# Codebook quantisation on one core: the lowest four steps of four weight tiles summed on TensorE instead of copied under masks

## The diff under test

For tiles 0 to 3, VectorE compares the normalised weight with the four lowest thresholds and writes masks of 0 and 1 in bf16. The rises between neighbouring values are split into three bf16 parts, and GpSimd puts each on a diagonal of 128 x 128. TensorE sums diagonal times mask in PSUM, 24 matmuls of 512 columns a tile, and ScalarE reads the sum with the lowest value as bias into w_q. The masked copies of these tiles start at piece 5. Tiles 4 to 7 are picked as before. w_q has four places for the first four tiles in place of two. The turns of x and of the weight, the splits, the deltas, the copies out of PSUM and the stores stand in another order.

```diff
@@ -56,6 +56,8 @@
     KH = C // 2
     STD = 2
     FIXED = 8
+    SUMMED = 4
+    SUMMED_TILES = 4
     SG = NG - RES - STD
     assert 1 << LEVELS == NCB == P and I == O and SG % 2 == 0 and O == 2 * H
 
@@ -88,8 +90,10 @@
         w_lo = at("w_lo", [P, 2, 2, KH, H], 32, F32R)
         x_hi = [at(f"x_hi{r}", [P, C, GR], 64 + 16 * r, F32R) for r in range(RES)]
         x_lo = [at(f"x_lo{r}", [P, C, GR], 72 + 16 * r, F32R) for r in range(RES)]
+        step_mask = [at(f"step_mask{i}", [P, SUMMED, I], kb, BF16) for i, kb in enumerate((8, 40))]
+        step_w = at("step_w", [P, 3, SUMMED, P], 24, BF16)
         w_raw = at("w_raw", [P, 3, I], 128)
-        w_q = at("w_q", [P, 2, I], 140)
+        w_q = [at(f"w_q{i}", [P, I], kb) for i, kb in enumerate((140, 144, 56, 60))]
         w_eff = at("w_eff", [P, C, Q, 32], 148)
         mask = at("mask", [P, 4, I], 152, BF16)
         delta = [at(f"delta{i}", [P, I], kb) for i, kb in enumerate((160, 164, 196))]
@@ -231,6 +240,10 @@
         c11, c12 = y_out[:, 0, 0:H], y_out[:, 0, H:O]
         c21, c22 = y_out[:, 1, 0:H], y_out[:, 1, H:O]
 
+        def q_of(t):
+
+            return w_q[t] if t < 4 else w_q[t % 2]
+
         def turned_x(g):
             return x_t1[:] if g == 1 else x_t[:]
 
@@ -239,12 +252,19 @@
             return w_eff[:, c0:c0 + P // 32, a], ident[:].rearrange("p (c i) -> p c i", i=32)
 
         def whole(t):
-            parts = [w.rearrange("p (a c i) -> p a c i", a=Q, c=C) for w in (w_q[:, t % 2], delta[t % 3][:])]
+            parts = [w.rearrange("p (a c i) -> p a c i", a=Q, c=C) for w in (q_of(t)[:], delta[t % 3][:])]
             return w_eff[:].rearrange("p c a i -> p a c i"), *parts
 
         def scaled(t):
             sc = scale[:, t * GROUPS:(t + 1) * GROUPS].unsqueeze(2).broadcast_to([P, GROUPS, GSIZE])
-            return w_q[:, t % 2].rearrange("p (g n) -> p g n", g=GROUPS), sc
+            return q_of(t)[:].rearrange("p (g n) -> p g n", g=GROUPS), sc
+
+        def summed_pieces(t):
+            return SUMMED if t < SUMMED_TILES else 0
+
+        def copied(t):
+
+            return FIXED * t - SUMMED * min(t, SUMMED_TILES)
 
         def rest(more, t, k):
 
@@ -295,10 +315,10 @@
             load_early(3)
             load_w(4)
             load_w(5)
+            store_units(0, 3)
             load_w(6)
-            store_units(0, 4)
+            store_units(3, 7)
             load_w(7)
-            store_units(4, 7)
             store_units(7, 16)
             sp.wait_ge(delta_made, OT)
             next_x(RES)
@@ -366,6 +386,18 @@
             then(pool.tensor_tensor(s_k[:], s_k[:], s_k1[:], ALU.subtract))
             pool.tensor_scalar(s_p1[:], s_k1[:], 127.0, 8388608.0, ALU.add, ALU.mult).then_inc(powers_made, 1)
             pool.tensor_scalar(s_p2[:], s_k[:], 127.0, 8388608.0, ALU.add, ALU.mult).then_inc(powers_made, 1)
+
+            pool.wait_ge(pieces_ready, 1)
+            then(pool.tensor_tensor(rise[:], pieces[:, 1, 1:SUMMED + 1], pieces[:, 1, 0:SUMMED], ALU.subtract))
+            for part in range(2):
+                then(pool.tensor_copy(rise_bf[:, part], rise[:]))
+                then(pool.tensor_tensor(rise[:], rise[:], rise_bf[:, part], ALU.subtract))
+            then(pool.tensor_copy(rise_bf[:, 2], rise[:]))
+            for k in range(SUMMED):
+                pool.tensor_tensor(step_w[:, :, k], ident[:].unsqueeze(1).broadcast_to([P, 3, P]),
+                                   rise_bf[:, :, k:k + 1].broadcast_to([P, 3, P]),
+                                   ALU.mult).then_inc(step_w_ready, 1)
+
             def split_resident(g):
                 pool.wait_ge(xhi_ready, g + 1)
                 pool.tensor_tensor(x_lo[g][:], turned_x(g), x_hi[g][:].bitcast(F32),
@@ -375,7 +407,7 @@
 
                 if t == 0:
                     pool.wait_ge(scale_ready, 1)
-                q, n = w_q[:, t % 2], w_raw[:, t % 3]
+                q, n = q_of(t)[:], w_raw[:, t % 3]
                 wg, sc = scaled(t)
                 pool.wait_ge(picked, t + 1)
                 pool.tensor_tensor(q, q, n, ALU.subtract).then_inc(q_less, 1)
@@ -396,8 +428,8 @@
             split_resident(1)
             for t in range(OT - 1):
                 finish(t)
-                if t in (0, 2):
-                    split_resident(2 + t // 2)
+                if t < 2:
+                    split_resident(2 + t)
 
 
             def sums(n, i):
@@ -524,20 +556,30 @@
                 dve.tensor_tensor(w_cols(w_lo, t), turned_w(), w_cols(w_hi, t).bitcast(F32),
                                   ALU.subtract).then_inc(wlo_ready, 1)
 
+            def steps_of(t):
+
+                if t >= 2:
+                    dve.wait_ge(summed, t - 1)
+                dve.wait_ge(normalized, t + 1)
+                for k in range(SUMMED):
+                    dve.tensor_scalar(step_mask[t % 2][:, k], w_raw[:, t % 3], pieces[:, 0, k + 1:k + 2], 0.0,
+                                      ALU.add, ALU.is_gt).then_inc(step_made, 1)
+
             def pick(t, first, last):
-                q = w_q[:, t % 2]
+                q = q_of(t)[:]
                 for k in range(first, last + 1):
-                    if k == 1:
+                    j = k - summed_pieces(t)
+                    if j == 1:
                         dve.wait_ge(wq_set, t + 1)
                     else:
-                        dve.wait_ge(piece_done, FIXED * t + k - 1)
-                    dve.wait_ge(mask_made, FIXED * t + k)
+                        dve.wait_ge(piece_done, copied(t) + j - 1)
+                    dve.wait_ge(mask_made, copied(t) + j)
                     dve.copy_predicated(q, mask[:, (t + k - 1) % 4].bitcast(U16),
                                         lists[:, NCB + k:NCB + k + 1].broadcast_to([P, I])).then_inc(piece_done, 1)
 
             def pick_rest(t):
-                q = w_q[:, t % 2]
-                dve.wait_ge(piece_done, FIXED * (t + 1))
+                q = q_of(t)[:]
+                dve.wait_ge(piece_done, copied(t + 1))
                 with dve.Fori(0, more) as i:
                     dve.wait_ge(rest_made, rest_masks(more, t, i * 2 + 2))
                     dve.nop(nofuse=True)
@@ -546,30 +588,52 @@
                     dve.copy_predicated(q, mask[:, (t + FIXED) % 4].bitcast(U16),
                                         value[:, 0:1].broadcast_to([P, I])).then_inc(rest_done, 1)
 
-            for t in range(OT):
-                pick(t, 1, 2 if t == 0 else 3)
-                if t in (2, 4, 6):
-                    lo_of_w(t - 2)
-                if t == 0:
-                    prepare_x(0)
-                pick(t, 3 if t == 0 else 4, 4)
+            def rest_of(t):
+                pick_rest(t)
+                dve.wait_ge(rest_done, rest(more, t + 1, 0))
+                dve.nop(nofuse=True).then_inc(picked, 1)
+
+            steps_of(0)
+            prepare_x(0)
+            add_delta(1)
+            normalize(1)
+            steps_of(1)
+            prepare_x(1)
+            prepare_x(2)
+            pick(0, 5, FIXED)
+            rest_of(0)
+            for t in (1, 2, 3):
+                if t == 3:
+                    pick(t, 5, 5)
+                    lo_of_w(1)
+                add_delta(t + 1)
+                normalize(t + 1)
+                if t < 3:
+                    steps_of(t + 1)
+                    pick(t, 5, 5)
+                pick(t, 6, 6)
+                if t == 2:
+                    lo_of_w(0)
+                    prepare_x(3)
+                pick(t, 7, FIXED)
+                rest_of(t)
+            for t in range(SUMMED_TILES, OT):
+                pick(t, 1, 1)
+                if t == 5:
+                    lo_of_w(3)
+                pick(t, 2, 4)
                 if t < OT - 1:
                     add_delta(t + 1)
                     normalize(t + 1)
-                if t == 0:
-                    prepare_x(1)
-                pick(t, 5, FIXED - 1)
-                if t in (2, 4, 6):
-                    lo_of_w(t - 1)
-                pick(t, FIXED, FIXED)
-                if t in (0, 2):
-                    prepare_x(2 + t // 2)
-                pick_rest(t)
-                dve.wait_ge(rest_done, rest(more, t + 1, 0))
-                dve.nop(nofuse=True).then_inc(picked, 1)
+                if t in (4, 6):
+                    lo_of_w(t - 2)
+                pick(t, 5, FIXED)
+                if t == 6:
+                    lo_of_w(5)
+                rest_of(t)
 
             dg, one = diagonal(OT - 1)
-            q, n = w_q[:, (OT - 1) % 2], w_raw[:, (OT - 1) % 3]
+            q, n = q_of(OT - 1)[:], w_raw[:, (OT - 1) % 3]
             wg, sc = scaled(OT - 1)
             dve.wait_ge(picked, OT)
             dve.tensor_tensor(q, q, n, ALU.subtract).then_inc(last_step, 1)
@@ -728,18 +792,24 @@
 
             def start_q(t):
 
-                if t >= 2:
-                    act.wait_ge(q_whole, t - 1)
-                act.copy(w_q[:, t % 2], pieces[:, 1, 0:1].broadcast_to([P, I])).then_inc(wq_set, 1)
```

(104 more changed lines are left out.)

## The program it belongs to

```python
cb = codebook / max(|codebook|)                       # 128 entries, not sorted
scale = exp(scale_log)
lora_delta = lora_B @ lora_A * (32 / 64)
normalized = (weight + lora_delta).reshape(O, I // 128, 128) / scale
idx = searchsorted((cb[:-1] + cb[1:]) * 0.5, normalized, side="left")
w = (cb[idx] - normalized) + normalized
w_eff = (w * scale).reshape(O, I) + lora_delta
out = x + x @ w_eff.T                                 # x is 128 x 64 x 1024, O = I = 1024, rank 64
```

## The kernel as it stood

| what | value |
|---|---|
| time, median of 3 runs | 741.61 us (740.48 to 743.17) |
| profiled execution | 741.31 us, span 739.5 us, granted clock 0.993 |
| PE busy over the span | 674.3 us, 91% |
| VectorE (DVE) busy | 461.5 us, 62% |
| ScalarE (ACT) busy | 264.5 us, 36% |
| GpSimd (POOL) busy | 224.8 us, 30% |
| 36 to 50 us | PE 3.78, DVE 13.65, ACT 13.05, POOL 10.87 us busy |
| 65 to 80 us | PE 8.80, DVE 14.46, ACT 10.31, POOL 5.75 us busy |
| 95 to 110 us | PE 11.85, DVE 11.31, ACT 7.12, POOL 8.21 us busy, granted clock 0.89 |
| 155 to 170 us | PE 15.00, DVE 13.97, ACT 4.85, POOL 2.94 us busy |
| 260 to 740 us | PE 475.73 of 480 us busy |

### Profiler output for the unedited kernel

One profiled execution on the slowest core, in us unless ns is written; L12 is line 12 of the kernel. 1 busy time (PEld: TensorE's weight loads), 2 busy tenths in 40 slices (PEclk: granted clock), 3 DMA queues, 4 the chain that ended last, 5 costly groups with the idle time before them and its releaser, 6 DMA issues.

```text
span 739.5 us, 9624 instructions
## 1 busy us (share of the span) xinstructions
PE 674.3 (91%) x3250; PEld 562.0 (76%) x3250; DVE 461.5 (62%) x497; ACT 264.5 (36%) x336; POOL 224.8 (30%) x165
## 2 busy tenths in 40 slices
PE   3233979898999999999999999999999999999997
PEld 1011968798988888888888888888888888888886
DVE  6999979897962555555555555555555555555542
ACT  2777857863422322222222222222222222222210
POOL 3286755550002222222222222222222222222210
PEclk9999999999999999999999999999999999999999
DMA  9431022170610334444443444434433333333311
GB/s 191 99 79 35 29 58 72 37 161 32 153 56 34 88 113 113 115 113 113 113 113 113 113 113 113 113 113 113 113 113 113 113 105 111 103 113 96 98 57 57
DMA packets 50068, 72.19 MB, mean 98 GB/s; under 512 B 4672, under 2 KB 41664, under 8 KB 50048
## 3 DMA queue, kind: packets, MB, share of 16 engines
q1 hardware_dynamic: 48864, 71.84, 34.8%
q10 hardware_dynamic: 1184, 0.10, 0.2%
HBM read 38.37 MB, written 33.55 MB: 97 GB/s over the span
## 4 chain that ended last, share of the span: by engine, by line
PE 83%; DVE 8%; ACT 3%; issue 2%; DMA 2%; POOL 1%; DVEq 0%; SPq 0%; ACTq 0%
PE acc L913 15%; PE p_delta L953 10%; PE p_delta L952 10%; PE p_delta L954 10%; PE acc L953 6%; PE p_turn L953 6%; PE acc L952 6%; PE p_turn L952 6%; PE acc L954 6%; PE p_turn L954 6%; DVE w_q L535 4%; ACT mask L745 1%; DMA out_dram<-y_out 1%; DVE w_q L546 1%; DMA y_out<-in_condB_codebook_dram 1%
## 5 line engine op out<-in xcount | busy, mean ns | idle before, releaser
L409 POOL TENSOR_TENSOR op_f_s<-op_f_a,op_f_b 128x512 f32<-128x512 f32 x26 | 33.6, 1290 | 407.6 <-DVE op_f_b L634 407.6
L815 ACT CAST op_hi_a<-op_f_a 128x1024 fp32r<-128x1024 f32 x26 | 27.4, 1052 | 273.0 <-DVE op_f_a L634 273.0
L913 PE MATMUL acc<-w_hi,x_hi 128*128 128x256 f32 (+1 forms) x320 | 96.5, 318 | 12.7 <-DVE w_lo L524 9.4
L913 PE MATMUL acc<-w_lo,x_hi 128*128 128x256 f32 (+1 forms) x320 | 94.9, 313 | 0.0
L913 PE MATMUL acc<-w_hi,x_lo 128*128 128x256 f32 (+1 forms) x320 | 94.8, 312 | 0.0
L535 DVE COPY_PREDICATED w_q<-mask,acc 128x1024 f32<-128x1024 uint16 x64 | 84.7, 1324 | 5.3 <-ACT mask L745 2.8
L952 PE MATMUL p_delta<-w_hi,op_hi_a 128*128 128x512 f32 x208 | 80.9, 389 | 0.0
L953 PE MATMUL p_delta<-w_lo,op_hi_a 128*128 128x512 f32 x208 | 80.9, 389 | 0.0
L954 PE MATMUL p_delta<-w_hi,op_lo_a 128*128 128x512 f32 x208 | 80.9, 389 | 0.0
L913 PEld LDWEIGHTS acc<-w_hi,x_hi 128*128 128x128 f32 x320 | 64.0, 200 | 19.9 <-DVE w_lo L524 10.6
L639 DVE TENSOR_TENSOR op_lo_a<-op_f_a,op_hi_a 128x1024 fp32r<-128x1024 f32 x26 | 31.9, 1226 | 65.9 <-POOL op_f_s L415 65.9
(11 more groups left out here) (129 smaller groups left out, 1513.9 us busy)
## 6 DMA issues: line engine op xcount, KB each, us to landing
x_raw<-in_x_dram SPq DMA_DIRECT2D x120, 256.0 KB, 5.4
out_dram<-y_out SPq DMA_DIRECT2D x56, 512.0 KB, 2.7
w_raw<-in_L_cond_weight_dram SPq DMA_DIRECT2D x8, 512.0 KB, 3.9
out_dram<-y_out SPq DMA_DIRECT2D x32, 128.0 KB, 2.2
x_even<-in_x_dram SPq DMA_DIRECT2D x8, 256.0 KB, 7.0
y_out<-in_L_cond_lora_B_dram SPq DMA_DIRECT2D x1, 256.0 KB, 4.9
a_sb<-in_L_cond_lora_A_dram SPq DMA_DIRECT2D x1, 256.0 KB, 6.4
y_out<-in_condB_codebook_dram ACTq DMA_DIRECT2D x1, 64.0 KB, 5.2
```

The lines of the kernel that those rows point to most:

```text
L409: pool.tensor_tensor(s3, a11, s1, ALU.subtract).then_inc(s_made, 1)
L815: act.copy(op_hi[k, i][:], op_f[k, i][:]).then_inc(op_hi_ready, 1)
L913: ins = pe.matmul(dst, xs, ws, start=first, stop=last)
```

## Expected

VectorE was taken to set the pace until the last weight tiles are split, TensorE alone from about 174 us. Terms 8.4 + 3.7 - 1.5 gave about 11 us earlier: 730.5 us, range 723 to 738.5.

## On the chip

Run time went up by 0.84%.

The changed kernel took 747.76 us (747.11 to 748.09, 4 runs) against 742.35 us before in the same series (740.48 to 743.17, 4 runs), a ratio of 1.0084 with a 95% interval of 1.0054 to 1.0113. The span of the profiled execution went from 739.5 to 745.7 us.

What follows compares the result with a forecast made beforehand.

Steps and rivals of the forecast that it cites:

- That estimates a step at 0.8 us, 12.8 us in all.: VectorE's 16 added tensor_scalar steps over 1024 columns: about 0.8 us each, 12.8 us in all.
- 8.4 less: VectorE: 21.2 us of masked copies removed, 12.8 us of steps added, leaving it about 8.4 us less.
- GpSimd's diagonals come while it waits.: GpSimd: its making of the diagonals was claimed to fall in its waiting time; no size given.
- should mostly hide: TensorE's sums, 5.7 to 9.2 us a tile, 23 to 37 us for four, mostly hidden in idle time before 73 us.
- should also remove part of VectorE's 3.7 idle us: VectorE, 95 to 110 us: ScalarE's lighter load, earlier third x turn and stores after load 6 cut 3.7 us idle.
- hand-over between engines: Tiles needing VectorE, TensorE and ScalarE in turn: expected to cost 1 or 2 us.
- Nearly all: Of about 11 us earlier, nearly all reaches the end; TensorE has 10 us idle time and slow stretches to absorb it.
- The way to the other side: Slow TensorE sums delay tile starts and first weight turns; about 12 us loss gives 745 us; slower had chance 0.07.

## Review

### Why the prediction was wrong

**The main cause.** The forecast was about 11 us faster, 730.5 us; the kernel came out slower, 747.76 us against 742.35. The 16 step masks (VectorE's comparisons with the four lowest thresholds, four a tile) took 27.8 us of VectorE's time where 12.8 were priced. The fast form of tensor_scalar, 0.74 us alone, waits for the GpSimd instruction that is running, and GpSimd runs long ones there: one step took 4.67 us beside a 4.50 us split of x. With the same masks made by a comparison with a PSUM operand, 1.22 us each beside any GpSimd work, the kernel took 739.54 us (0.9976 of the kernel before in the same series, where the changed kernel had 1.0084). With GpSimd's instructions cut short and VectorE's untouched, two groups of four steps fell from 8.67 and 8.59 us to 3.67 and 3.60.

The Trainium skill, "SBUF — State Buffer", section "Who interferes with whom", says that tensor_scalar in a 2-port mode and GpSimd exclude each other for a whole instruction, and that a VectorE instruction with one SBUF input outside these modes does not contend. The traces agree for VectorE: 4.67 us beside the split of x, and 1.214 to 1.221 us for the form with one input in PSUM.

**"That estimates a step at 0.8 us, 12.8 us in all."** This is the term that failed. The rate was right for a step alone (0.741 us measured). Its rows came from the first 20 us, where little ran on GpSimd; the steps run where GpSimd is busy more than half of the time: 32.4 us of the 58 from 15 to 73 us in the kernel before, which gave the warning ahead of time, and 37.9 us in the changed one. VectorE was left with 27.8 - 21.2 = 6.6 us more, not 8.4 less. Of the 17.3 us between the forecast and the measured time, the price of the steps is 27.8 - 12.8 = 15.0 us of VectorE's time.

**"GpSimd's diagonals come while it waits."** They came in GpSimd's idle time, at 16.9 us, in 4.09 us for four, but the first four steps met them and took 3.92 us in place of 3.0.

**TensorE's sums "should mostly hide".** Right. They took about 6.7 to 7.5 us each, inside the 5.7 to 9.2 priced. With a third of the matmuls the kernel took 747.71 us, no less than with all.

**ScalarE's lighter load and the new order "should also remove part of VectorE's 3.7 idle us" between 95 and 110 us.** This came in the main: VectorE was busy 13.99 of these 15 us, where it had been busy 11.31, and its waits for w_hi from 15 to 180 us fell from 7.0 to 1.7 us. For the hand-over between engines 1 to 2 us were priced; VectorE waited 0.8 us for a w_q that ScalarE reads from the sum.

**"Nearly all" of the 11 us "should reach the end."** Wrong, and a second error apart from the price of a step. First, the sum was made over the whole stretch and not by place. Up to the split that frees the first product VectorE does 16 masked copies in place of 25 (those of the loop included), which saves 9 x 1.33 = 12.0 us, but all 16 steps, 27.8 us, and one more turn of x, 2.3 us. That is 18.1 us more; the first product came 18.9 us later. Even at 12.8 us the steps would have cost more there than the copies saved. TensorE then makes up much of it, with 154.8 us from the first product to the end of the whole row tiles where it needed 166.8, since fewer waits are left.

Second, the changed kernel loses time at the last turn of the weight, that of tile 7. The new order puts it two units earlier in TensorE's program than before. TensorE reached it and waited (us in total, times, longest), with two units still to do behind the wait:

```profile
PE p_turn L990 <- DVE w_eff L650: 3.1, 1, 3.1
```

From the end of w_eff for tile 7 to the end of the whole row tiles the changed kernel took 74.8 us, the kernel before 72.3. With w_eff of tile 7 4.3 us late, that makes the 6.8 us that reach the end. It also takes from a gain: with the masks made by the comparison with a PSUM operand, w_eff of tile 7 was ready at 164.04 us, 3.6 us earlier than before the change, but the whole row tiles ended only 1.1 us earlier. With one step mask a tile in place of four it was ready 12.0 us earlier, and they ended 8.2 us earlier.

**The way to the other side.** The text named a late first turn of the weight and about 745 us, but through TensorE's sums at the slow rate. The late start was right, the engine was not.

**What is open.** No run moved the last turn back by two units, so what that would give is not shown. How much of the 4.3 us of tile 7 is VectorE's own longer work and how much TensorE's late start is not separated either. How much the late place of the second weight split costs by itself was not tried. In the changed kernel w_eff of tile 1 is ready at 75.2 us and split at 91.95; before, it was ready at 68.8 and split at 73.1.

### What to carry to other kernels

A VectorE instruction is not priced by its shortest sample: look at what GpSimd does in the stretch where it will run. Where GpSimd is busy with long instructions, a slower form that does not wait for it, here with its second operand in PSUM, can win: 1.22 us against 1.80 on average. Sum a trade by place too: what is paid before the first product and saved after it moves the start of the engine that sets the pace, here by 18.9 us. And where an engine works in order, look at what stands behind a wait: here TensorE waited 3.1 us with two units left that needed nothing of tile 7.

### What the runs showed of the hardware

- tensor_scalar of 1024 f32 columns into bf16 with a per-partition scalar took 0.741 us alone, 2.4 to 2.8 us between GpSimd instructions of about 2.4 us, and 4.67 us behind one of 4.5 us. The Trainium skill, "VectorE: DVE Perf Modes", section "Mode 2×_2P — use both read ports for one tensor", explains the fast rate by one tensor read through both ports; the trace agrees as far as 0.74 us against 1.22 for tensor_tensor shows.
- The loss is lopsided: VectorE's step grew by up to 3.9 us, while GpSimd's scaling grew by 0.33 us, its delta sum by 0.3 and its short diagonal add from 0.45 to 0.79, each less than the 0.741 us of a step.
- In the stretch of the short bursts of bf16 matmuls the clock was not at its upper level throughout. From 50 to 65 us the granted clock was 0.73, so parts of it at 1.2 GHz, where the kernel before had 1.00. The first unit at 92 us took 5.04 us, with a granted clock of 0.56 from 92 to 97.1 us, against 2.87 for a later one. The kernel before also began its units slowly: its matmuls took 0.41 us each up to 77 us and 0.28 from there on.
- One or two copies in the dynamic loop take 4 to 4.5 us in every trace where their like take 1.3, and their place moves between kernels: at 39.3 us in the kernel before, at 85.0 in the changed one, at 49.8 and 69.0 with one step a tile. The cause was not looked into.
